# Earlier last output sums and prefix-product loads at the end of a segmented RWKV scan beside a product-key expert layer

## The diff under test

In the last tile's experts, the down products of steps 1 and 2 of the last round all stand in step 2. The last readout goes from steps 3 to 6 of that round (16 rows each) to steps 14 and 15 of the last scan round and steps 0 and 1 after it (12, 8, 12 and 32 rows). The copy of `ps_f` and the stores follow the readout. The load of the prefix products goes ahead of the eight loads of v rows, and so does the wait for the readout's stores.

```diff
 LAST_EXPERTS_AT = {"one_hots": (-1, 1, 2, 3, 4, 5, 6, 7), "weights": (0, 1, 3, 4, 5, 6, 7, 8),
                    "weigh": (3, 4, 5, 6, 7, 8, 9, 10),
-                   "down": (0, 0, 0, 0, 0, 0, 1, 1, 1, 1, 1, 1, 2, 2, 2, 2)}
+                   "down": (0, 0, 0, 0, 0, 0, 2, 2, 2, 2, 2, 2, 2, 2, 2, 2)}
...
 Y_AT = ({14: (0, 12), 15: (0, 8), 16: (0, 4), 18: (0, 8), 19: (1, 6), 21: (1, 12), 23: (1, 14)},
         {16: (0, 10), 17: (0, 8), 18: (0, 6), 19: (0, 8), 21: (1, 14), 23: (1, 18)},
-        {19: (0, 16), 20: (0, 16), 21: (1, 16), 22: (1, 16)})
+        {14: (0, 12), 15: (0, 8), 16: (0, 12), 17: (1, 32)})
...
             def end_loads():
 
+                sp.wait_ge(s_k_y, 64 * rounds)
+                load_kept(k_prod, 4, s_e_kp)
                 sp.wait_ge(s_k_v, 16 * rounds)
                 sp.wait_ge(s_dvk, rounds * J)
                 for s in range(FIRST):
...
                                              [[QT * C, P // STEPS], [C, STEPS], [1, C]])).then_inc(s_e_kp, 16)
-
-                sp.wait_ge(s_k_y, 64 * rounds)
-                load_kept(k_prod, 4, s_e_kp)
                 load_kept(k_y, 0, s_e_ky)
                 load_kept(k_rows, 1, s_e_ky)
```

## The computation

```python
def step(S, inp):
    r_, w_, k_, v_, kk_, b_ = inp
    sab = jnp.einsum('bhvk,bhk->bhv', S, kk_)
    S = S * jnp.exp(w_)[:, :, None, :] + sab[..., None] * b_[:, :, None, :] + v_[..., None] * k_[:, :, None, :]
    y = jnp.einsum('bhvk,bhk->bhv', S, r_)
    return (S, y)
_, y = jax.lax.scan(step, S0, (rh, wh, kh, vh, kkh, bh))
# group norm of y per head, plus bonus, times gate, then @ output.T
...
h = jnp.einsum('bsd,bshkd->bshk', x, w_down)
h = jax.nn.gelu(h, approximate=False) * scores
out = jnp.einsum('bshk,bshkd->bsd', h, w_up)
...
xn = _layernorm(x, axis=-1)
s = attention(xn)
g = _silu(experts(xn))
x = x + s * g
```

## Baseline

| | |
|---|---|
| time, median of 3 runs | 1338.85 us (1336.44 to 1340.24) |
| time of the profiled execution | 1338.77 us |
| its span, slowest core (4) | 1337.0 us (all cores 1324.3 to 1337.0) |
| TensorE (PE) busy | 1113.8 us, 83% |
| VectorE (DVE) busy | 1136.6 us, 85% |
| GpSimd (POOL) busy | 914.9 us, 68% |
| ScalarE (ACT) busy | 348.6 us, 26% |
| DMA, mean over the span | 40 GB/s, in a peak near the end 174 GB/s over a slice of 33.4 us |

### Its profile

The page is one execution under the profiler, slowest core; times in us unless marked ns, Lnnn a source line. Parts: engine busy times, 40 slices in busy tenths (PEclk is TensorE's granted clock), DMA queues, the critical chain, the costliest instruction groups (busy, mean ns, idle before and its releaser), DMA issues.

```text
span 1337.0 us, 23485 instructions; the slowest of 8 cores (1324.3 to 1337.0 us)
## 1 busy us (share of the span) xinstructions
PE 1113.8 (83%) x8198; PEld 917.5 (69%) x8198; DVE 1136.6 (85%) x3578; ACT 348.6 (26%) x867; POOL 914.9 (68%) x1164
## 2 busy tenths in 40 slices
PE   2666859889988989799988998798889998777887
PEld 2444638677776768687867777677768787656875
DVE  3298798999999999989998999999998999885325
ACT  0412221513161314222150315131421315001013
POOL 0258896778787887779777877788786977873000
PEclk9665978988898999978987889899996898789977
DMA  9201010101010111101010101011010101000350
GB/s 308 88 14 32 19 51 9 39 19 42 22 39 19 31 35 22 35 1 52 13 38 19 42 23 31 27 31 34 13 45 1 40 13 39 11 7 5 97 174 33
DMA packets 81430, 53.96 MB, mean 40 GB/s; under 512 B 53408, under 2 KB 78112, under 8 KB 80288
## 3 DMA queue, kind: packets, MB, share of 16 engines
q1 hardware_dynamic: 81312, 52.47, 13.8%
HBM read 41.97 MB, written 10.49 MB: 39 GB/s over the span
## 4 chain that ended last, share of the span: by engine, by line
DVE 39%; PE 33%; POOL 10%; issue 9%; ACT 6%; DMA 1%; SPq 1%; DVEq 0%; POOLq 0%; ACTq 0%
PE ps_a L1557 8%; PE ps_f L1557 8%; PE ps_h L1557 8%; PE ps_u L1557 7%; DVE ring L1533 5%; DVE t_kk L1516 5%; DVE ps_u L1522 4%; POOL zr L711 3%; POOL t_dvk L736 3%; POOL t_dvk L742 2%; POOL zr L707 2%; DVE scores L1182 2%; PE ps_s L1557 1%; DVE topi L1139 1%; DVE scores L1127 1%
## 5 line engine op out<-in xcount | busy, mean ns | idle before, releaser
L736 POOL TENSOR_TENSOR t_dvk<-ring,decay 128x384 f32<-128x384 f32 x256 | 230.6, 901 | 198.4 <-DVE ring L1533 198.4
L1557 PE MATMUL ps_u<-t_kk,cst 128*128 128x384 f32 x512 | 257.2, 588 | 129.3 <-DVE t_kk L1516 128.4
L1557 PEld LDWEIGHTS ps_f<-zr,cst 128*128 128x128 f32 x2048 | 267.7, 209 | 19.8 <-issue 6.1
L1557 PE MATMUL ps_f<-zr,cst 128*128 128x96 f32 x2048 | 270.8, 292 | 0.0
L711 POOL TENSOR_TENSOR zr<-ring,r_t 128x256 f32<-128x256 f32 x256 | 217.1, 864 | 0.0
L1557 PEld LDWEIGHTS ps_u<-t_kk,cst 128*128 128x128 f32 x512 | 87.5, 210 | 167.4 <-DVE t_kk L1516 163.2
L1522 DVE TENSOR_TENSOR ps_u<-ps_u,behind 128x384 f32<-128x384 f32 x256 | 141.8, 554 | 51.5 <-PE ps_u L1557 51.0
L742 POOL TENSOR_TENSOR t_dvk<-t_dvk,vk 128x128 f32<-128x128 f32 x256 | 162.7, 635 | 24.2
L1557 PE MATMUL ps_h<-xh,wdown 128*128 128x128 f32 x1024 | 138.7, 293 | 25.2 <-ACT gh L922 24.9
L1557 PEld LDWEIGHTS ps_h<-xh,wdown 128*128 128x128 f32 x1024 | 131.6, 206 | 40.1 <-ACT gh L922 35.8
L1557 PE MATMUL ps_h<-wup,gh 128*128 128x256 f32 x512 | 144.0, 434 | 5.9 <-DVE gh L1277 5.9
(11 more groups left out here) (265 smaller groups left out, 1684.8 us busy)
## 6 DMA issues: line engine op xcount, KB each, us to landing
vk<-v_scratch SPq DMA_DIRECT2D x128, 128.0 KB
x_in<-in_x SPq DMA_DIRECT2D x16, 256.0 KB, 2.7
wdown<-in_down SPq DMA_DIRECT2D x1, 4096.0 KB, 24.7
wup<-in_up SPq DMA_DIRECT2D x1, 4096.0 KB, 36.1
zr<-kept SPq DMA_DIRECT2D x3, 1024.0 KB, 9.9
cst<-in_params SPq DMA_DIRECT2D x1, 2651.5 KB, 11.1
kept_v<-xxx SPq DMA_DIRECT2D x16, 128.0 KB, 1.9
kept<-yr SPq DMA_DIRECT2D x32, 64.0 KB, 2.0
```

The source lines that it names most:

```text
L736: gp.tensor_tensor(v(t_dvk, 0, *STATE), state_after(j - 1), of_step(decay[turn.par], j), ALU.mult).then_inc(s_pd, 1)
L1557: return te.matmul(o, lhs, rhs, start=first, stop=last)
```

## Timing with the edit

The edit hardly moved the run time (+0.35%).

The changed kernel takes 1344.51 us (median of 22 runs) against 1340.05 us of the kernel before in the same comparison (22 runs): a ratio of 1.0035, 95% interval 1.0019 to 1.0051, that is 4.7 us slower (2.5 to 6.8).

A forecast was written before the change was run, and what follows sets the result against it. Two chains bound the kernel's end: TensorE's down products, weights with readout and up products; and readout, store, loads. Down products 14.2 us later, 4.6 returned, up products 9.6 later, next products 6.8 later: 1345.6 us, 8 in 10 between 1339.5 and 1351.

The forecast's parts named there:

- The wait for DMA ahead of the first products after the loop: Before the first products after the loop: 2.83 us of waiting for DMA goes, as readout and loads move forward.
- The down products: In the last tile's experts: they end 14.2 us later, with half the readout ahead of them and half among them.
- the half of the readout ahead of them: Before the first down product: 7.6 us of readout, of which 1.0 us idle in the scan step is used, leaving 6.6.
- the half among them: In the middle of the down products: costs 7.6 us, in a stop that hides at most 0.69 us of gelu wait.
- Four passes of the weights: Behind the down products: passes without readout give back 4.6 us, since VectorE's own work then sets the pass.
- The first products after the loop: After the up products, which end 9.6 us later: these start 6.8 us later than in the kernel before.
- The sum: Whole kernel: 1345.6 us, slower with chance 0.73, within 0.3% 0.18, faster 0.09.
- strongest way to be wrong: Stages from 1281 us on: the half clock goes along with the wait, giving 5 us or more back, time near 1340.
- a risk of 4 us: Between the weights: TensorE, then mostly idle, gets the 0.50 clock, adding some 4 us.
- the order of the loads is worth nothing by itself: At the loads after the readout: the first products wait for all nine, so reordering them alone gains nothing.

## Looking back

### Why the prediction was right on the direction and a little high on the size

The kernel got 4.7 us slower. The main cause: on its way to the up products TensorE now does the last 64 readout rows (14.4 us of matmuls at 0.1125 us each) ahead of and between the down products, where its chain was bound by TensorE and gelu in turn and had few free moments. The stretch from the last scan step to the last gelu grew from 25.4 to 37.0 us. At their old place, between the weights, the same rows ran beside VectorE's one-hots and weighing, and taking them away gave back only 4.7 us of the 14.4 (from the last gelu to the last weighing 21.9 us became 17.2). With 28 of the rows left out, the start of the first products after the loop came 6.5 us earlier at the new place and only 2.0 us earlier at the old one.

Point by point:

- The wait for DMA ahead of the first products after the loop was forecast to go. It went: 2.4 us in the mean of the cores before, none after. It bounded what the move could win, and that was less than the move cost.
- The down products were forecast to end 14.2 us later (6.6 for the half of the readout ahead of them, 7.6 for the half among them). They end 12.2 us later: 0.6 us in the last scan step, 4.9 us up to the first down product and 6.7 us among them. This is the term that was mis-sized. Each half takes 7.2 us, not 7.6: the 3.79 us of a block hold its pipelined end, and the next instruction starts after 3.64. The first half then found 1.7 us of free time instead of the 1.0 us of one scan step. The second half found 0.2 us on seven of the eight cores before, where none was forecast (the down products there end 7.0 us later); on the eighth the clock fell to 0.50 among the down products of the kernel before, which cost it 2.5 us and makes the mean of 6.7.
- Four passes of the weights (each from one start of the one-hots to the next) were forecast to return 4.6 us, because VectorE's work then sets the pass. They return 4.7, with 3.35 us for a pass in place of 4.43. But that the sizes agree is in part luck. In four of eight cores before, the first readout block of the weights ran in part at the half clock and the stretch took 22.7 us; in the other four it took 21.1, and there only 3.9 us came back: VectorE's wait of 1.61 us stands there three times and not four. Such a block on core 6 before:

```profile
1231.99 5.42 PE L1557 MATMUL ps_f<-zr,cst 128*128 128x96 f32 x32
```

- The first products after the loop were to start 6.8 us later, and that was the whole forecast loss. They start 5.4 us later: 4.8 from the last state on, and the 0.6 of the scan step. With the 2.1 us that came back behind them (below) the stages hold some 3 of the 4.7 us; the rest is not told apart from the scatter of the cores.
- The sum held everything behind them as it was. It got 2.1 us shorter. Of this 0.9 us lies in the 11.1 us from the first products to the first start of a segment (the small products on `k_fin`), 10.2 after. Windows of core 4 before, where TensorE had waited, and of core 6 after, where it had not:

```profile
1269.70:1273.30 3.60, 3.57 (x17) 2.93 (x18) 0.00 (x0) 1.76 (x3) 0.00 (x0) 0.54 1.00 338
```

```profile
1274.96:1278.40 3.44, 2.92 (x23) 2.29 (x22) 0.98 (x2) 2.33 (x5) 0.00 (x0) 1.00 0.00 0
```

  The clock is 0.54 (mostly the 1.2 GHz level) in the first and 1.00 (2.4 GHz) in the second. On eight cores before, and on eight with only the loads in the new order, a wait of 0.25 to 1.41 us goes with 10.2 or 10.3 us for this stretch and one of 2.2 to 4.2 us with 11.1 to 11.5 us. The Trainium skill, TensorE: Matmul & The Clock Gate, section "What's actually happening", has the same two levels, 1.2 GHz after idling and 2.4 GHz after activity; the trace agrees, with 0.50 and 1.00 in its windows. The prediction had named another stretch as its strongest way to be wrong: the half clock from the first start of a segment on would go, for 5 us or more. It did not go: TensorE still stands idle for 2.98 us there, and core 6 after has 0.52 in the 5 us behind it. But it ended sooner on three of the four cores after, and from that start to the end of the kernel 54.6 us became 53.4, the other 1.2 us. The 5 us that follow, on core 4 before and core 6 after:

```profile
1286.09:1291.09 5.00, 5.00 (x18) 4.28 (x17) 0.38 (x2) 0.00 (x0) 0.00 (x0) 0.50 0.04 12
```

```profile
1290.16:1295.16 5.00, 5.00 (x27) 4.50 (x25) 0.56 (x3) 0.00 (x0) 0.00 (x0) 0.80 0.00 0
```

  In this window the clock is 0.50 to 0.55 on five of the eight cores before, and the rest of the kernel takes 55.4 to 55.9 us there; on three of the four cores after it is 0.80 or 0.81, with 53.1 us. With 28 of the readout rows left out at the new place it is 0.50 on all eight, with 55.7 to 55.9 us, though these cores waited for no DMA either. So the way back came in part; what sets the length of the half clock here is open, and the time that hangs on it came by luck.
- The clock was forecast as a risk of 4 us: TensorE would fall to 0.50 between the weights. It did fall there, and it cost next to nothing (core 6 after):

```profile
1247.00:1251.00 4.00, 0.95 (x32) 0.88 (x32) 3.53 (x7) 0.00 (x0) 0.00 (x0) 1.00 0.98 302
1251.00:1255.00 4.00, 1.55 (x53) 1.50 (x54) 3.46 (x7) 0.00 (x0) 0.00 (x0) 0.53 1.00 365
1255.00:1259.00 4.00, 1.50 (x50) 1.31 (x46) 2.96 (x6) 0.00 (x0) 0.00 (x0) 0.50 1.01 427
```

  A weights block of 32 matmuls took 0.95 us at 1.00 and 1.01 us at 0.50, not twice as long, and TensorE waits for VectorE between them anyway. The up products met the half clock near their start on seven of eight cores before as well, and grew only from 10.55 us (core 4) to 10.89; on core 1 before, at 1.00 throughout, they took 8.90 us. The Trainium skill, TensorE: Matmul & The Clock Gate, section "Wait — 56ns, not 53.3ns?", says that start to start never drops below about 25 ns however few the columns; in the kernel before, the 32 weights matmuls from 1240.51 to the readout at 1241.32 stand 25 ns apart, which agrees.
- That the order of the loads is worth nothing by itself holds for the changed kernel: with the old order put back, the loss is the same (1346.73 us, ratio to the kernel before 1.0048, interval 1.0032 to 1.0064). With the new order alone on the kernel before, the mean wait fell from 2.4 to 1.8 us, which the prediction, looking only at how many loads are waited for, had left out; the time moved by 2.1 us with an interval that holds zero.

### What to carry to other kernels

Work that stood in a chain paced by another engine was paid in part only here; before such work is moved to relieve a wait, price it at both places: how much of it the new place hides, and what the old one gives back when it is gone. An engine that then waits for the pacing engine shows that the return is used up. Here a wait of 2.4 us at the end of one chain could not pay for 12 us put into the other, even though 4.7 us of them came back.

### What the runs showed of the hardware

The half clock cost the 32-column f16 matmuls 6% (0.95 to 1.01 us for a block of 32), but a readout block of 96-column f32 matmuls 43% (3.79 to 5.42 us, with 0.67 granted over it), and the up products 10.55 us in place of 8.90, with the half clock at their start only. In the stretch behind the first products after the loop it cost about 1 us. The clock fell to 0.50 between the weights although no wait of TensorE there was longer than 2.34 us; it was busy 6.03 of 17.2 us.

Heavy loads beside the weights showed no cost: with the DMA engines 0.84 to 0.94 busy and 295 to 331 GB/s over that stretch (four cores of the changed kernel), VectorE's one-hots took the 0.42 and 1.22 us that they took before.
